# Six homes for the weight sums from the first chunk on, a later copy of the plain weights, and other places for the scaling of H on VectorE

## The chip, the core and the metric

The kernel runs on one core of a Trainium2 chip. The metric is the device time of one execution in microseconds, as a median of several runs. TensorE multiplies, VectorE and ScalarE evict and transform, GpSimd adds weight sums and reduces over partitions, and SyncE's queue issues most of the transfers.

## What is computed

Two blocks with residuals over 64 batches of 64 x 512 values; each batch chooses a mixing matrix and an adapter by its number:

```python
y  = einsum('bct,bcd->bdt', x, mix_w[mix_idx])            # mix over channels
x1 = x + (silu(y @ gate_w.T * gate_s) * (y @ up_w.T * up_s)) @ down_w.T * down_s
H  = x1 @ W.T + scalings[ad] * (x1 @ A[ad].T) @ Bm[ad].T  # adapter
q_x = clip(round(H / s)) * s,   s = max(|H| of the token) / 127
q_w = ternary(weight),  alpha = mean(|weight|)
out = x1 + q_x @ q_w.T + bias
```

The weights gate_w, up_w and down_w hold whole numbers; the kernel tests that they and sums of them fit a shorter float form and has a slower path if they don't.

## The kernel before

The tokens are worked through in 8 chunks of 512 (8 batches each). Everything is kept transposed: 128 of the 512 features on the partitions, tokens along the free side. The 1408 hidden features are 11 tiles of 128. A float32 operand is split in a high and a low part, and each product is two or three matmuls.

Chunk 0 loads the weights and tests them. Chunk 1 runs the plain way, `chunk(1)`: for each tile four gate and four up weights by high and low part, and a down product two tiles later. In its middle (at tile `H_AT` = 3) it computes the adapter products and H of chunk 0, and at tile `FFN_AT` = 7 the quantised product of chunk 0. Chunks 2 to 7 run `fast_chunk`: the gate and up products of two tiles (a slot; six slots, one of a single tile) are made from seven products of sums of blocks instead of eight plain ones. Within chunk c, H of chunk c-1 is computed after slot 1 and its quantised product within slot 4. Chunks 2 to 6 are a loop, chunk 7 is written out with a tail of its own.

The seven products need sums of weight blocks. GpSimd computes them in chunk 0 and 1 as 22 halves, four additions each (`sum_half`). A half is written to one of six homes of 128 x 512: two of the tile `sums` (homes 4, 5) and four of `w_stage` (homes 0 to 3). From there ScalarE's queue copies it to the DRAM tensor `prep` (`keep_sums`), and VectorE tests it (`test_sums`). GpSimd uses a home again when the half in it before is tested and its copy has landed. `w_stage` has other uses: home 2 is `xa` (the adapter's product), homes 0 and 1 are `deq`, home 0 also serves `make_mask`, home 3 a block of y. `SUM_HOMES` lists the home of each half, `SUMS_AT` the tiles at which later halves are kept and tested, and `SUMS_FIRST` how many halves GpSimd computes ahead of its reduction of the maxima of H (`max_all`).

`prep` also takes plain gate and up weights, two DRAM to DRAM copies of 2816 and 1408 KB on SyncE's queue. Behind them on that queue stand, in this order: the rows and mixing matrices of chunk 2 (`load_mix(2)`), the adapters of chunk 1 (`load_own(1)`, eight pieces of three transfers), the stores of chunk 0 (`store(0)`), the columns of chunk 1 (`load_cols`), and three loads of `prep` into `ffn0` (`load_part(0, True)`, `(0, False)`, `(1, True)`), without which the slots of chunk 2 can't begin. A queue works in order and a wait holds all that is behind it.

H is quantised on VectorE: maxima, scale, reciprocal, then for each of two pairs of row blocks three steps (`quantise_step(n, pair, 0..2)`: scaling 128 x 1024, clipping, rounding to bf16 `q`). `ffn_tile` on TensorE waits for pair 0 at its first two matmuls and for pair 1 at the third.

The order on each engine is the order of the code; semaphores alone hold engines back.

Of the kernel before, what the change touches and what calls it, by code (L numbers as in the profile page):

```python
# [24 lines left out]
ALU = mybir.AluOpType  # L25
# [15 lines left out]
def adaln_ffn_kernel(nc, x_rows, x_cols, mix_idx, adapter_idx, mix_w, ffn0_w, vectors,  # L41
# [26 lines left out]
    SUMS_AT = {2: (5, 6), 5: (14,), 6: (15, 16), 7: (17, 18, 19), 8: (20,), 9: (21,)}  # L68
    SUMS_FIRST = 14
# [37 lines left out]
    with ExitStack() as ctx:  # L107
# [290 lines left out]
        def of_tile(i):  # L398
            for tiles in SLOTS:
                if i in tiles:  # L400
                    j = tiles.index(i)
                    return gated[:, :, j * W:(j + 1) * W], (j if len(tiles) == 2 else LAG)
# [29 lines left out]
        SUM_HOMES = (4, 5, 3, 4, 5, 3, 0, 1, 4, 5, 3, 0, 1, 4, 5, 3, 2, 4, 5, 3, 2, 4)  # L432
# [16 lines left out]
        def _(sp):  # L449
# [107 lines left out]

            sp.dma_start(prep[:, :, 0:2, :].rearrange("p i x t -> p i (x t)"), ffn0_w[:, :, 0, :]).then_inc(a_kept, 16)
# [89 lines left out]
        def _(pe):  # L648
# [294 lines left out]
            def fast_chunk(c, last, exact):  # L943
# [42 lines left out]
                late = downs(c, by_tile(SLOTS[4]), (0, 0, 1, 1, 6) if last else (2, 1, 2, 2, 1))  # L986
                slot(c, 5, exact, late, last)
                if last:
                    for m in range(KD):
                        for i in SLOTS[5]:  # L990
                            down_one(c, i, m, exact)
# [146 lines left out]
        def _(act):  # L1138
# [44 lines left out]
            def chunk(c):  # L1183
                for half in (3, 4):
                    keep_sums(half)
                silu(c, 0, False)
                hid_high(c, 0, False)
                x1_high(c - 1)
                for i in range(1, TILES):
                    if i == H_AT:  # L1190
                        keep_sums(7)
                        xa_high(c - 1)
                        for half in (8, 9, 10, 11):
                            keep_sums(half)
                        for m in range(KD):
                            copy_h((c - 1) * KD + m + 1, m, bank[H_BANKS[m]][:], slice(0, TOK))
                            if m in (1, 2):
                                keep_sums(11 + m)
                    for half in sums_at(i):
                        keep_sums(half)  # L1200
                    if i == TILES - 1:
                        keep_block(FAST, 0, True)
                        keep_block(FAST, 1, True)
                        operand_high(FAST, 0, True)
                        keep_block(FAST, 2, True)
                        keep_block(FAST, 3, True)
                        operand_high(FAST, 1, True)
                    silu(c, i, False)
                    if not at_end(c, i):
                        hid_high(c, i, False)  # L1210
# [42 lines left out]
            def fast_hid_high(c, i):  # L1253
# [4 lines left out]
                if s == 0:  # L1258
                    act.wait_ge(down_tile, c * (TILES - 1))
                    act.wait_ge(acc_done, c * KD)  # L1260
                elif slot < LAG:
                    before = [t for t in range(i) if of_tile(t)[1] == slot][-1]
                    act.wait_ge(down_tile, c * (TILES - 1) + before + 1)
                else:
                    act.wait_ge(down_tile, c * (TILES - 1))
# [131 lines left out]
            for half in range(3):  # L1397
# [35 lines left out]
        def _(dve):  # L1433
# [224 lines left out]
            def chunk(c):  # L1658
                for half in (3, 4):
                    test_sums(half)  # L1660
                hidden(c, 0, False)
                x1(c - 1)
                hid_low(c, 0)
                x1_low(c - 1)
                for i in range(1, TILES):
                    if i == H_AT:
                        test_sums(7)
                        xa_mask(c - 1, (bank[XA_BANK],))
                        xa_low(c - 1)
                        for half in range(8, SUMS_FIRST):  # L1670
                            test_sums(half)
                        h_max(c - 1, every)
# [27 lines left out]
            def fast_chunk(c, last):  # L1700
# [35 lines left out]
                fast_hidden(c, 2, 0)  # L1736
                fast_hid_low(c, SLOTS[2][0])
                fast_hid_low(c, SLOTS[2][1])
                up_sum(c, 3, 1)
                quantise_step(n, 0, 0, every)  # L1740
# [3 lines left out]
                quantise_step(n, 0, 1, every)  # L1744
                quantise_step(n, 0, 2, every)
# [41 lines left out]
                fast_hidden(c, 5, 0)  # L1787

# [37 lines left out]
            for i in range(TILES):  # L1826
# [19 lines left out]
                if i == 8:  # L1846
# [5 lines left out]
                    dve.wait_ge(alpha_done, 2)  # L1852

                    dve.tensor_scalar(q_stage[:], q_stage[:], wsum[:, 3:4], 1.0, ALU.mult, ALU.min
                                      ).then_inc(qw_step, 1)
                if i == 9:
                    dve.wait_ge(qw_step, 1)
                    dve.tensor_scalar(q_stage[:], q_stage[:], -1.0, ROUND, ALU.max, ALU.add).then_inc(qw_step, 1)
                    dve.wait_ge(qw_step, 2)
                    dve.tensor_scalar(qw[:], q_stage[:], -ROUND, None, ALU.add).then_inc(qw_done, 1)  # L1860
# [3 lines left out]
            test_sums(2)  # L1864
            make_mask()
# [36 lines left out]
        def _(pool):  # L1902
# [26 lines left out]
            def sum_half(half):  # L1929
# [14 lines left out]
                elif home < 2:  # L1944
                    pool.wait_ge(mask_step, 9)
                elif home == 2:
                    pool.wait_ge(xa_lo_done, 1)
                    pool.wait_ge(xa_top_done, 1)
# [67 lines left out]
```

## Time and profile before

| | us |
|---|---|
| median of 3 runs | 671.08 (671.03 to 672.24) |
| profiled execution | 671.76 |
| its span | 669.9 |
| TensorE busy | 645.6 (96%) |
| VectorE busy | 458.6 (68%) |
| ScalarE busy | 296.2 (44%) |
| GpSimd busy | 68.6 (10%) |

The chain that ended last is made up of TensorE for 84%, VectorE for 8%, time without a seen cause 3%, DMA 2%. Chunk 0 takes the span to 71 us, chunk 1 to 159 us; then each chunk takes 79.7 us, and the tail begins at about 633 us. Busy time on TensorE is taken up to modelled ends of matmuls: a matmul of 512 columns stands with 0.39 us, while such matmuls follow each other every 0.23 us. A wait that the profile shows is therefore about 0.16 us shorter than what it costs.

### The profile page before, as it was taken

The numbers are of one execution on the slowest core, as the hardware profiler recorded it, in microseconds if no ns is written. First come the engines' busy times: TensorE is split into PE (matmuls) and PEld (weight loads), VectorE is DVE, ScalarE is ACT, GpSimd is POOL, SyncE is SP. The second block draws the span as 40 slices with busy tenths as digits, with TensorE's granted clock in tenths as the row PEclk, the third lists the DMA queues.
The fourth block names the chain that finished last, engine by engine and source line by source line (L and its number), as shares of the span: only waits on it lengthen the run. The fifth ranks groups of instructions, "written<-read, shape, count | busy, mean of one in ns | idle before, by whom it ended". The sixth has DMA issues, their size and how long they took to land.

```text
span 669.9 us, 14130 instructions
## 1 busy us (share of the span) xinstructions
PE 645.6 (96%) x4772; PEld 554.5 (83%) x4772; DVE 458.6 (68%) x676; ACT 296.2 (44%) x535; POOL 68.6 (10%) x123
## 2 busy tenths in 40 slices
PE   7999999999999999999999999999999999999986
PEld 4888877678987899978989799887998789997875
DVE  3877886776738775578736877378773877557566
ACT  3663232116533564336634366244753356433351
POOL 2103734730010000100001000010001000010000
PEclk7999999999999999999999999999999999999998
DMA  7685788687309982298714995078940887228502
GB/s 247 218 325 159 159 250 272 124 275 267 116 9 246 269 285 88 76 243 284 242 48 133 242 317 177 23 198 233 330 131 4 224 237 262 97 75 232 135 2 64
DMA packets 121304, 122.61 MB, mean 183 GB/s; under 512 B 76818, under 2 KB 86946, under 8 KB 121010
## 3 DMA queue, kind: packets, MB, share of 16 engines
q1 hardware_dynamic: 114722, 115.44, 57.9%
q10 hardware_dynamic: 6448, 6.62, 2.9%
q8 instruction: 23, 0.38, 0.2%
q14 instruction: 15, 0.12, 0.1%
q0 software_dynamic: 96, 0.05, 0.0%
HBM read 106.61 MB, written 19.79 MB: 189 GB/s over the span
## 4 chain that ended last, share of the span: by engine, by line
PE 84%; DVE 8%; issue 3%; DMA 2%; ACT 1%; SPq 1%; POOL 1%; ACTq 0%; DVEq 0%; POOLq 0%
PE banks L889 31%; PE accs L704 21%; PE banks L704 9%; PE banks L755 3%; PE banks L756 3%; PE banks L757 3%; PE banks L795 3%; PE banks L654 2%; PE banks L767 2%; DVE h L1594 1%; DVE h L1591 1%; DMA prep<-w_stage 1%; PE banks L1058 1%; PE banks L787 1%; PE banks L786 1%
## 5 line engine op out<-in xcount | busy, mean ns | idle before, releaser
L704 PE MATMUL accs<-hid_hi,ffn 128*128 128x512 f32 x352 | 139.2, 395 | 0.9 <-DVE hid_lo L1462 0.9
L704 PE MATMUL accs<-hid_lo,ffn 128*128 128x512 f32 x352 | 138.6, 394 | 0.0
L889 PEld LDWEIGHTS banks<-ffn 128*128 128x128 f32 x792 | 103.7, 190 | 6.9
L889 PE MATMUL banks<-ffn 128*128 128x256 f32 x792 | 107.7, 284 | 0.0
L889 PEld LDWEIGHTS banks<-y_lo,ffn 128*128 128x128 f32 x528 | 70.0, 188 | 10.8 <-ACT hid L1242 6.5
L889 PE MATMUL banks<-y_lo,ffn 128*128 128x256 f32 x528 | 77.1, 286 | 0.6 <-ACT hid L1242 0.5
L1249 ACT ACTIVATE gated<-banks,vecs 128x256 f32<-128x256 f32 x132 | 56.2, 473 | 47.5 <-PE banks L889 45.3
L1462 DVE SCALAR_TENSOR_TENSOR hid_lo<-gated,vecs,hid_hi 128x512 fp32r<-128x512 f32 x68 | 49.5, 750 | 40.2 <-ACT hid_hi L1266 40.2
L704 PEld LDWEIGHTS accs<-hid_hi,ffn 128*128 128x128 f32 x352 | 66.4, 189 | 11.8 <-DVE hid_lo L1462 1.8
L704 PEld LDWEIGHTS accs<-hid_lo,ffn 128*128 128x128 f32 x352 | 66.5, 189 | 9.0
L889 PE MATMUL banks<-y_hi,ffn 128*128 128x256 f32 x528 | 70.6, 285 | 0.3 <-ACT banks L1236 0.3
L889 PEld LDWEIGHTS banks<-y_hi,ffn 128*128 128x128 f32 x528 | 66.8, 191 | 3.1 <-ACT banks L1236 1.3
L704 PE MATMUL banks<-y_hi,ffn 128*128 128x512 f32 x168 | 65.6, 390 | 0.9 <-DVE w_stage L1608 0.9
L704 PE MATMUL banks<-y_lo,ffn 128*128 128x512 f32 x168 | 65.4, 389 | 0.0
L1266 ACT ACTIVATE hid_hi<-gated,vecs 128x512 fp32r<-128x512 f32 x68 | 46.8, 716 | 36.4 <-DVE gated L1479 35.9
L1242 ACT ACTIVATE hid<-banks 128x512 f32<-128x512 f32 (+1 forms) x72 | 40.5, 563 | 45.7 <-PE banks L889 44.5
L1479 DVE TENSOR_TENSOR gated<-hid,gated 128x512 f32<-128x512 f32 (+1 forms) x72 | 46.2, 642 | 18.5 <-ACT gated L1249 16.9
L1906 POOL PARTITION_ALL_REDUCE per_token<-per_token x7 | 12.5, 1789 | 440.4 <-DVE per_token L1572 434.3
L1473 DVE TENSOR_TENSOR hid<-banks,hid 128x512 f32<-128x512 f32 (+1 forms) x72 | 45.9, 638 | 9.4 <-PE banks L889 6.5
L755 PE MATMUL banks<-x_hi,w_hi 128*128 128x512 f32 x112 | 43.9, 392 | 1.4 <-ACT h L1167 1.4
L1236 ACT ACTIVATE banks<-banks 128x512 f32<-128x512 f32 (+1 forms) x36 | 19.7, 546 | 58.0 <-PE banks L889 58.0
L756 PE MATMUL banks<-x_lo,w_hi 128*128 128x512 f32 x112 | 43.8, 391 | 0.0
(182 smaller groups left out, 950.6 us busy)
## 6 DMA issues: line engine op xcount, KB each, us to landing
ffn<-prep SPq DMA_DIRECT2D x30, 1024.0 KB, 6.2
ffn<-prep SPq DMA_DIRECT2D x30, 768.0 KB, 4.8
xc<-x_cols SPq DMA_DIRECT2D x32, 256.0 KB, 5.2
b_own<-b_split SPq DMA_DIRECT2D x128, 64.0 KB, 3.0
out<-xc SPq DMA_DIRECT2D x32, 256.0 KB, 2.3
xr<-x_rows SPq DMA_DIRECT2D x7, 1024.0 KB, 8.3
a_own<-a_split SPq DMA_DIRECT2D x64, 64.0 KB, 3.9
xc<-ffn_w SPq DMA_DIRECT2D x4, 768.0 KB, 4.3
```

Of the source, the lines that this page charges most:

```text
L704: mm = pe.matmul(psum, lhs[k][exact], part if exact else part.bitcast(F32), start=first and k == 0 and part is hi[k], stop=last and k == n ...
L755: pe.matmul(psum, whi, hi, start=first, stop=False)
L756: pe.matmul(psum, whi, lo, start=False, stop=False)
L757: return pe.matmul(psum, wlo, hi, start=False, stop=last)
L795: mm = pe.matmul(psum, qw[:, k, m * P:(m + 1) * P], q[:, k, toks], start=(k == 0), stop=(k == KD - 1))
L889: mm = pe.matmul(psum[:, j * W:(j + 1) * W], w if exact else w.bitcast(F32), y if exact else y.bitcast(F32), start=first and j == 0 and k ...
L1242: act.activation(parts[half][:, width(s)], bank[SUM_BANK][:, width(s)], ACT.Copy).then_inc(part_kept, 1)
L1249: mm = act.activation(gates[half][:, cols], bank[P0_BANK if half == 0 else SUM_BANK][:, cols], ACT.Silu, scale=gs[:, i:i + 1])
L1266: act.activation(halves(hid_hi[:, slot, :]), of, ACT.Copy, scale=us[:, i:i + 1]).then_inc(hid_hi_done, 1)
L1462: dve.scalar_tensor_tensor(out=halves(hid_lo[:, slot, :]), in0=of, scalar=us[:, i:i + 1], in1=halves(hid_hi[:, slot, :].bitcast(F32)), op0 ...
L1473: dve.tensor_tensor(parts[half][:, width(s)], bank[UP_BANK][:, width(s)], parts[half][:, width(s)], ALU.add).then_inc(hid_done, 1)
L1479: dve.tensor_tensor(gates[half][:, width(s)], parts[half][:, width(s)], gates[half][:, width(s)], ALU.mult).then_inc(hid_done, 1)
```

## The change

- Chunk 1's halves use all six homes from the start (`SUM_HOMES`), 18 instead of 14 halves come ahead of the maxima, and their copies and tests stand at other places on ScalarE and VectorE; the later halves come at tiles 7 to 9. The mask of the adapters is made in chunk 0, and the three large steps on the ternary weight move from chunk 0 into chunk 1 (`ternary_weights`).
- SyncE waits for 18 halves ahead of the copies of plain weights.
- In each fast chunk the three scaling steps of pair 0 stand further ahead on VectorE.
- The last tile's operand goes to the third buffer of `hid_hi` and `hid_lo` instead of the second, and in the last chunk two more down products come ahead of the last product, and the closing down products run in another order.

```diff
-    SUMS_AT = {2: (5, 6), 5: (14,), 6: (15, 16), 7: (17, 18, 19), 8: (20,), 9: (21,)}
-    SUMS_FIRST = 14
+    SUMS_AT = {7: (18, 19), 8: (20,), 9: (21,)}
+    SUMS_FIRST = 18
...
-                    return gated[:, :, j * W:(j + 1) * W], (j if len(tiles) == 2 else LAG)
+                    return gated[:, :, j * W:(j + 1) * W], (LAG if len(tiles) == 1 or i == TILES - 1 else j)
...
-        SUM_HOMES = (4, 5, 3, 4, 5, 3, 0, 1, 4, 5, 3, 0, 1, 4, 5, 3, 2, 4, 5, 3, 2, 4)
+        SUM_HOMES = (4, 5, 3, 1, 2, 0, 4, 5, 3, 1, 0, 4, 5, 3, 1, 0, 4, 5, 3, 2, 4, 5)
...
+            sp.wait_ge(half_summed, 4 * SUMS_FIRST)
             sp.dma_start(prep[:, :, 0:2, :].rearrange("p i x t -> p i (x t)"), ffn0_w[:, :, 0, :]).then_inc(a_kept, 16)
...
-                late = downs(c, by_tile(SLOTS[4]), (0, 0, 1, 1, 6) if last else (2, 1, 2, 2, 1))
+                late = downs(c, by_tile(SLOTS[4]), (0, 0, 2, 2, 4) if last else (2, 1, 2, 2, 1))
...
-                    for m in range(KD):
+                    for ms in ((0, 1), (2, 3)):
                         for i in SLOTS[5]:
-                            down_one(c, i, m, exact)
+                            for m in ms:
+                                down_one(c, i, m, exact)
...
-                for half in (3, 4):
+                for half in (4, 5, 6):
                     keep_sums(half)
                 silu(c, 0, False)
+                keep_sums(7)
                 hid_high(c, 0, False)
                 x1_high(c - 1)
...
+                for m in range(KD):
+                    copy_h((c - 1) * KD + m + 1, m, bank[H_BANKS[m]][:], slice(0, TOK))
+                    if m in (1, 2):
+                        for half in (11 + 2 * m, 12 + 2 * m):
                             keep_sums(half)
+                keep_sums(17)
+                for i in range(H_AT, TILES):
...
+                dve.wait_ge(sums_kept[2], 16)
+                xa_mask(c - 1, (bank[XA_BANK],))
+                test_sums(10)
+                xa_low(c - 1)
+                hidden(c, 2, False)
+                hid_low(c, 2)
+                for half in (11, 12, 13):
+                    test_sums(half)
+                ternary_weights()
+                for half in range(14, SUMS_FIRST):
+                    test_sums(half)
+                dve.wait_ge(qw_done, 1)
+                h_max(c - 1, every)
...
                 fast_hidden(c, 2, 0)
+                quantise_step(n, 0, 0, every)
                 fast_hid_low(c, SLOTS[2][0])
+                quantise_step(n, 0, 1, every)
                 fast_hid_low(c, SLOTS[2][1])
                 up_sum(c, 3, 1)
-                quantise_step(n, 0, 0, every)
+                quantise_step(n, 0, 2, every)
                 fast_hidden(c, 3, 1)
                 up_sum(c, 3, 0)
                 fast_hidden(c, 3, 0)
-                quantise_step(n, 0, 1, every)
-                quantise_step(n, 0, 2, every)
                 quantise_step(n, 1, 0, every)
...
+            def ternary_weights():
+                dve.wait_ge(alpha_done, 2)
+                dve.tensor_scalar(q_stage[:], q_stage[:], wsum[:, 3:4], 1.0, ALU.mult, ALU.min).then_inc(qw_step, 1)
+                dve.wait_ge(qw_step, 1)
+                dve.tensor_scalar(q_stage[:], q_stage[:], -1.0, ROUND, ALU.max, ALU.add).then_inc(qw_step, 1)
+                dve.wait_ge(qw_step, 2)
+                dve.tensor_scalar(qw[:], q_stage[:], -ROUND, None, ALU.add).then_inc(qw_done, 1)
```

VectorE's queue in a fast chunk, from the last product of the hidden values of slot 2 on, before (register instructions left out; `hid_lo` is the low part of a tile's hidden values, `h` and `q` are the steps of quantising):

```order
L1479 TENSOR_TENSOR gated<-hid,gated 128x512
L1462 SCALAR_TENSOR_TENSOR hid_lo<-gated,vecs,hid_hi 128x512
L1473 TENSOR_TENSOR hid<-banks,hid 128x256
L1591 TENSOR_TENSOR h<-h,per_token 128x1024
L1479 TENSOR_TENSOR gated<-hid,gated 128x256
L1473 TENSOR_TENSOR hid<-banks,hid 128x256
L1479 TENSOR_TENSOR gated<-hid,gated 128x256
L1594 TENSOR_SCALAR h<-h 128x1024
L1598 TENSOR_SCALAR q<-h 128x1024
L1591 TENSOR_TENSOR h<-h,per_token 128x1024
L1594 TENSOR_SCALAR h<-h 128x1024
L1598 TENSOR_SCALAR q<-h 128x1024
```

The same stretch of VectorE's queue in the changed kernel:

```order
L1489 TENSOR_TENSOR gated<-hid,gated 128x512
L1601 TENSOR_TENSOR h<-h,per_token 128x1024
L1472 SCALAR_TENSOR_TENSOR hid_lo<-gated,vecs,hid_hi 128x512
L1604 TENSOR_SCALAR h<-h 128x1024
L1472 SCALAR_TENSOR_TENSOR hid_lo<-gated,vecs,hid_hi 128x512
L1483 TENSOR_TENSOR hid<-banks,hid 128x256
L1608 TENSOR_SCALAR q<-h 128x1024
L1489 TENSOR_TENSOR gated<-hid,gated 128x256
L1483 TENSOR_TENSOR hid<-banks,hid 128x256
L1489 TENSOR_TENSOR gated<-hid,gated 128x256
L1601 TENSOR_TENSOR h<-h,per_token 128x1024
L1604 TENSOR_SCALAR h<-h 128x1024
```

All three steps of pair 0 now stand ahead of slot 3's last sum and product; behind these only pair 1's three steps are left.

VectorE's queue in chunk 1, from tile 2's low part to the maxima of H, before (`inexact` is a test of a half):

```order
L1456 TENSOR_TENSOR hid_lo<-hid,hid_hi 128x512
L1511 TENSOR_REDUCE inexact<-w_stage 128x1
L1547 TENSOR_TENSOR w_stage<-banks,mask 128x512
L1521 TENSOR_TENSOR xa_rest<-w_stage,xa_hi 64x512
L1511 TENSOR_REDUCE inexact<-sums 128x1 x2
L1511 TENSOR_REDUCE inexact<-w_stage 128x1 x3
L1511 TENSOR_REDUCE inexact<-sums 128x1
L1557 TENSOR_REDUCE per_token<-h 128x512
```

The same place in the changed kernel, from tile 1's low part to the ternary weight:

```order
L1466 TENSOR_TENSOR hid_lo<-hid,hid_hi 128x512
L1521 TENSOR_REDUCE inexact<-w_stage 128x1 x2
L1557 TENSOR_TENSOR w_stage<-banks,mask 128x512
L1521 TENSOR_REDUCE inexact<-w_stage 128x1
L1531 TENSOR_TENSOR xa_rest<-w_stage,xa_hi 64x512
L1460 SCALAR_TENSOR_TENSOR hid<-banks,vecs,gated 128x512
L1466 TENSOR_TENSOR hid_lo<-hid,hid_hi 128x512
L1521 TENSOR_REDUCE inexact<-sums 128x1 x2
L1521 TENSOR_REDUCE inexact<-w_stage 128x1
L1811 TENSOR_SCALAR per_token<-per_token,wsum 128x2048
L1813 TENSOR_SCALAR per_token<-per_token 128x2048
L1815 TENSOR_SCALAR qw<-per_token 128x2048
```

The adapter's mask product stands ahead of tile 2 now, and four more tests and the maxima follow the ternary weight.

SyncE's queue around the copies of plain weights, before:

```order
L488 DMA b_own<-b_split 16x1024
L558 DMA prep<-ffn_w 1408x512
L559 DMA prep<-ffn_w 1408x256
L451 DMA xr<-x_rows 128x4x512 [waits mix_done]
L338 DMA mixw<-mix_w 64x64
L479 TENSOR_LOAD ad_i [waits h_done]
```

And in the changed kernel:

```order
L489 DMA b_own<-b_split 16x1024
L560 DMA prep<-ffn_w 1408x512 [waits half_summed]
L561 DMA prep<-ffn_w 1408x256
L452 DMA xr<-x_rows 128x4x512 [waits mix_done]
L338 DMA mixw<-mix_w 64x64
L480 TENSOR_LOAD ad_i [waits h_done]
```

The order is the same; the wait for 72 additions (18 halves) is new, and all that follows stands behind it.

## Rows read from the trace of the kernel before

**Rows 1.** Waits: engine, line, releaser: us in total, times, longest

```profile
PE banks L795 <- DVE q L1598: 7.9, 7, 1.2
```

**Rows 2.** One fast chunk: start:end, us, busy us of each engine, clock, DMA

```profile
239.15:318.88 79.73, 78.57 (x623) 69.34 (x622) 54.34 (x81) 37.66 (x72) 1.78 (x1) 1.00 0.62 186
```

**Rows 3.** Chain that ended last, a fast chunk: start, us, what

```profile
290.92 0.44 DVE hid L1473
...
291.81 0.62 DVE h L1594
...
293.06 1.23 DVE h L1591
...
294.31 0.71 DVE h L1594
...
295.04 0.70 DVE q L1598
```

**Rows 4.** Timeline of TensorE, same chunk: start, us, instruction, [idle before, releaser]

```profile
294.02 0.61 PE L795 MATMUL banks<-q,qw 128*128 128x512 bf16 x2
295.79 0.61 PE L795 MATMUL banks<-q,qw 128*128 128x512 bf16 x2 [1.16 <-DVE q L1598]
```

**Rows 5.** Timeline of VectorE, same chunk, slots 2 and 3

```profile
284.73 0.69 DVE L1479 TENSOR_TENSOR gated<-hid,gated 128x512 f32<-128x512 f32 x1
286.29 0.75 DVE L1462 SCALAR_TENSOR_TENSOR hid_lo<-gated,vecs,hid_hi 128x512 fp32r<-128x512 f32 x1 [0.87 <-ACT hid_hi L1266]
287.95 0.75 DVE L1462 SCALAR_TENSOR_TENSOR hid_lo<-gated,vecs,hid_hi 128x512 fp32r<-128x512 f32 x1 [0.91 <-ACT hid_hi L1266]
...
290.12 0.43 DVE L1479 TENSOR_TENSOR gated<-hid,gated 128x256 f32<-128x256 f32 x1
```

**Rows 6.** Timeline of TensorE, chunk 1: all its waits

```profile
98.23 0.36 PE L786 MATMUL banks<-xa_hi,b_own 128*128 128x256 f32 x1 [0.98 <-DVE xa_rest L1521]
...
104.05 0.50 PE L755 MATMUL banks<-x_hi,w_hi 128*128 128x512 f32 x1 [1.41 <-ACT h L1167]
...
130.68 3.20 PE L795 MATMUL banks<-q,qw 128*128 128x512 bf16 x14 [0.90 <-DVE q L1598]
134.80 0.50 PE L704 MATMUL banks<-y_hi,ffn 128*128 128x512 f32 x1 [0.93 <-DVE w_stage L1608]
```

**Rows 7.** Timeline of GpSimd, end of chunk 0 and chunk 1

```profile
66.56 1.44 POOL L1954 TENSOR_TENSOR sums<-ffn,sums 128x128 f32<-128x128 f32 x1
...
99.32 0.46 POOL L1949 TENSOR_TENSOR w_stage<-ffn 128x128 f32<-128x128 f32 x1 [10.25 <-DMA prep<-w_stage]
```

**Rows 8.** Timeline of VectorE, same stretch

```profile
66.20 1.48 DVE L1858 TENSOR_SCALAR per_token<-per_token 128x2048 f32<-128x2048 f32 x1
...
91.58 0.69 DVE L1456 TENSOR_TENSOR hid_lo<-hid,hid_hi 128x512 fp32r<-128x512 f32 x1 [0.70 <-ACT hid_hi L1163]
92.19 1.27 DVE L1511 TENSOR_REDUCE inexact<-w_stage 128x1 f32<-128x512 uint16 x2
```

**Rows 9.** Timeline of SyncE's queue, chunk 1: start and us of the issue

```profile
88.65 0.62 SPq L558 DMA_DIRECT2D prep<-ffn_w  x1
...
90.30 8.65 SPq L451 DMA_DIRECT2D xr<-x_rows  x1
...
112.10 0.59 SPq L481 DMA_DIRECT2D a_own<-a_split  x1
...
132.45 0.32 SPq L488 DMA_DIRECT2D b_own<-b_split  x1
...
142.90 2.14 SPq L576 DMA_DIRECT2D ffn<-prep  x3
```

**Rows 10.** Timeline of TensorE: the first two products of chunk 2

```profile
158.94 2.07 PE L889 MATMUL banks<-ffn 128*128 128x256 f32 x16
```

**Rows 11.** Transfers from 40 to 165 us: issue, count, KB, median us to landing

```profile
ffn<-prep SPq DMA_DIRECT2D x3, 1024.0 KB, 7.8
```

**Rows 12.** Timeline of ScalarE, tail: the last tile's high part

```profile
636.29 0.72 ACT L1266 ACTIVATE hid_hi<-gated,vecs 128x512 fp32r<-128x512 f32 x1 [0.49 <-PE accs L704]
```

More of the change, by code:

```diff
@@ L1183, in chunk @@
             def chunk(c):
-                for half in (3, 4):
+                for half in (4, 5, 6):
                     keep_sums(half)
                 silu(c, 0, False)
+                keep_sums(7)
                 hid_high(c, 0, False)
                 x1_high(c - 1)
[L1189 to L1193, printed above, removed]
+                for half in (8, 9):
+                    keep_sums(half)
+                silu(c, 1, False)
+                silu(c, 2, False)
+                hid_high(c, 1, False)
+                xa_high(c - 1)
+                for half in (10, 11, 12):
+                    keep_sums(half)
+                hid_high(c, 2, False)
+                for m in range(KD):
+                    copy_h((c - 1) * KD + m + 1, m, bank[H_BANKS[m]][:], slice(0, TOK))
+                    if m in (1, 2):
+                        for half in (11 + 2 * m, 12 + 2 * m):
                             keep_sums(half)
[L1195 to L1198, printed above, removed]
+                keep_sums(17)
+                for i in range(H_AT, TILES):
                     for half in sums_at(i):
@@ L1260, in fast_hid_high @@
                     act.wait_ge(acc_done, c * KD)
-                elif slot < LAG:
+                elif slot < LAG or i == TILES - 1:
                     before = [t for t in range(i) if of_tile(t)[1] == slot][-1]
@@ L1396, in _ @@
                         act.activation(w_hi[:, k, :], w_stage[:, k, :], ACT.Copy).then_inc(w_hi_done, 1)
-            for half in range(3):
+            for half in range(4):
                 keep_sums(half)
@@ L1658, in chunk @@
             def chunk(c):
-                for half in (3, 4):
-                    test_sums(half)
+                test_sums(6)
                 hidden(c, 0, False)
+                test_sums(7)
                 x1(c - 1)
@@ L1664, in chunk @@
                 x1_low(c - 1)
[L1665 to L1672, printed above, removed]
+                hidden(c, 1, False)
+                hid_low(c, 1)
+                for half in (8, 9):
+                    test_sums(half)
[9 more added lines that the diff above has]
+                for half in range(14, SUMS_FIRST):
+                    test_sums(half)
+                dve.wait_ge(qw_done, 1)
+                h_max(c - 1, every)
+                for i in range(H_AT, TILES):
                     if i == FFN_AT:
@@ L1851, in _ @@
                     dve.reciprocal(wsum[:, 3:4], wsum[:, 2:3]).then_inc(alpha_done, 1)
-                    dve.wait_ge(alpha_done, 2)
-                    dve.tensor_scalar(q_stage[:], q_stage[:], wsum[:, 3:4], 1.0, ALU.mult, ALU.min
-                                      ).then_inc(qw_step, 1)
                 if i == 9:
[L1857 to L1860, printed above, removed]
+                    make_mask()
             for half in (0, 1):
@@ L1863, in _ @@
             y_low(1, banks)
-            test_sums(2)
-            make_mask()
+            for half in range(2, 6):
+                test_sums(half)
             chunk(1)
@@ L1943, in sum_half @@
                     pool.wait_ge(sums_kept[home], homes_kept(home, half))
-                elif home < 2:
+                    if home == 2:
+                        pool.wait_ge(xa_lo_done, 1)
+                        pool.wait_ge(xa_top_done, 1)
+                elif home == 0:
                     pool.wait_ge(mask_step, 9)
-                elif home == 2:
-                    pool.wait_ge(xa_lo_done, 1)
-                    pool.wait_ge(xa_top_done, 1)
                 pool.tensor_tensor(s1, u1, u2, ALU.add).then_inc(half_summed, 1)
```

## The prediction

> **What bounds the kernel now.** The list of waits comes first: TensorE waits in total 7.9 us for the quantised values, seven times, at most 1.2 us each [rows 1]. Then the busy times of one fast chunk: TensorE is busy 78.57 of 79.73 us [rows 2], so 1.16 us are open, and the timeline shows that they are one wait: two matmuls on pair 0 of `q` start at 294.02, the third, which needs pair 1, at 295.79 with 1.16 us idle ahead of it [rows 4]. A matmul of this width follows the last one after 0.23 us, so the third could have come at 294.02 + 0.46 = 294.48; the wait costs 1.31 us. The chain that ended last runs there over VectorE's queue [rows 3]. In chunk 1 TensorE has four waits, 0.98, 1.41, 0.90 and 0.93 us [rows 6], for the adapter's low part, for a copied bank of H, for `q`, for the first dequantised tile. Together 4.22, and 4.9 us with the 0.16 us that modelled ends hide in each. So TensorE is the bound, and what a gap costs is what it costs the kernel.
>
> **The fast chunks.** Behind slot 3's last sum (290.92) and product, the chain does pair 0's clip (from 291.81, 0.62 us on the chain) and rounding (0.61 with the gap to 293.06), then scaling 1.23, clip 0.71 and rounding 0.70 of pair 1 [rows 3]. In the change pair 0's three steps are ahead of that sum, so pair 1's scaling begins at 291.81: 291.81 + 1.23 + 0.02 + 0.71 + 0.03 + 0.70 = 294.50, with the issue's 0.05 294.55 against 295.79. The gain is 1.24 us a chunk; TensorE's own time was 294.48, so 0.07 us of waiting stay. Do the steps cost something where they go? Pair 0's scaling begins when slot 2's last product ends, 284.73 + 0.69 = 285.42, where VectorE now idles 0.87 us for ScalarE [rows 5]. At 1.23 less the overlap of 0.08 it ends at about 286.57, so the first low part begins 0.3 us later than 286.29. The clip (0.69) ends at about 287.9, and the second low part begins at 287.95 anyway, after 0.91 us of idling [rows 5]. The rounding (0.69) falls between the next sum, which ends at about 289.0, and the product at 290.12 [rows 5]. I take these at nothing: they lie in idle time, and TensorE shows no wait for low parts there. If that cover were gone the first low part's 0.3 us would be paid, 1.8 us over six chunks. Six chunks run this code (five in the loop, one behind it): 6 x 1.24 = **7.4 us**, bounds 5.6 and 7.9 (6 x 1.31).
>
> **Chunk 1, the path to H.** The mask of the adapters leaves its start and the three ternary steps come in, about 1.4 us each (the row has 1.48 [rows 8]), but behind the adapter's low part. That part now needs only tile 1's low part (91.58 [rows 8]), two tests, the mask product and one test ahead of it, and ends at about 94.4; TensorE asks for it at 97.2 [rows 6]. The first of these waits goes. The second was ScalarE standing behind a half that GpSimd computed late, since that waited 10.25 us for a copy to land [rows 7]. With six homes and SyncE's big copies held back, the halves kept ahead of the first two banks (10 to 12) are long done. It goes too. H then comes 2.7 us earlier, and VectorE does not stand behind half 14 between the two quantising pairs any more, so `q` (at about 125.2 by the same durations) is ahead of TensorE's need at 126.5, and the first dequantised tile ahead of its reader. I take all four waits as gone: **4.9 us**, bounds 2.7 (the first two alone) and 4.9. A new wait of up to 0.3 us is possible at the chunk's start, where ScalarE issues a fourth copy ahead of the high parts of y; I take 0.
>
> **Chunk 1, SyncE's new wait.** This gives the gain back. In the row SyncE issues the copies of plain weights at 88.65 [rows 9]; now it waits for half 17, the 18th. When is that done? VectorE ends tile 1's low part at about 91.2 (1 us ahead of the row's 92.27, as the mask is gone) and then does ten instructions of about 0.63 (tests: 1.27 for two [rows 8]) and one wait of 0.70 like the row's: 98.2. Then the ternary steps to 102.4. Half 15 waits for the copy of half 10 from home 0, issued behind `xa_hi` at about 93.7; with 3 us to land GpSimd begins it at 96.7 and ends at 98.5 (four additions of 0.46 [rows 7]). Half 16's additions meet the ternary steps: beside such a step of 1.48 us an addition took 1.44 instead of 0.46 [rows 7, 8]. So three additions last as long as the three steps, and half 16 ends at about 103.1, half 17 at 104.9. **The wait ends at about 105**, bounds 102 (no meeting) and 115 (one more wait like the 10.25).
>
> By the Trainium skill, "SBUF — State Buffer", Who interferes with whom, the port pair that VectorE and GpSimd share is locked for a whole instruction by whichever issues first, and the other blocks. Then additions would also hold VectorE, the three steps would last up to 3 x 0.46 longer and everything behind would come 1.4 us later, at 663.9 instead of the 662.5 below; the row's 1.48 us was measured beside additions, so I add nothing.
>
> What is queued behind: rows and matrices of chunk 2, adapters of chunk 1, stores, columns, then the loads of the first slots. Before, 112.10 - 88.65 = 23.5 us went from the copies to the adapters, 8.65 of it the issue of the rows held up by the copies; the adapters took from 112.10 to 132.8, 20.7 us, bound by issues [rows 9]. Then 10.1 us to the load at 142.90, mostly waits for results, which will be ready now; without them eight issues of about 0.55, 4.4 us (estimate). The 23.5 is at most that, and at least about 13 if nothing is held up (without the 8.25 that the rows' issue took too long and 2 us on the matrices). I take 20.4, near the row: the same copies stand ahead, with about three halves' copies beside them instead of five. So the load is issued at 105 + 20.4 + 20.7 + 4.4 = 150.5, and lands 7.8 us later [rows 11], at 158.3. TensorE's first product of chunk 2 stood at 158.94 [rows 10] and would be ready at 158.94 - 4.9 = 154.0. It waits 4.3 us, and of the 4.9 us **0.6** are left. Bounds: no wait (load at 143), or 8 us more.
>
> **The tail.** The last tile's high part waits 0.49 us for TensorE to be done with the second buffer [rows 12]; with the third it doesn't. Two down products are done ahead of the last product, which so starts 0.47 us later, but not all of that is on the path, as VectorE was busy until 0.3 us after it. By laying the same durations again, the eight closing products end about **0.6 us** earlier; bounds -0.3 and 1.0.
>
> **Sum.** 7.4 + 0.6 + 0.6 = 8.6 us, against the profiled execution 671.76 - 8.6 = 663.2. That execution lies 0.7 above the median, so for the median 671.08 - 8.6 = **662.5**.
>
> **Rivals.**
> - *No wait for weights*: SyncE is quicker, the load is out by 146. For it: stores and columns go without waiting, and GpSimd may be early. Then chunk 1 gives 4.9: 671.08 - 7.4 - 4.9 - 0.6 = 658.2.
> - *A longer wait than I forecast*: half 17 at 108 to 113, so 3 to 8 us more: 666 to 670.
> - *Slower*: half 17 stands behind one more copy that lands as late as that of the 10.25 us wait. With its end at 116 the load lands at 169.3, TensorE waits 15.3 us, and the time is 671.08 - 12.9 + 15.3 = 673.5. It is slower by over 0.2% (1.3 us, about what can be told from no change) from 115 on. Against it: the copies that made that wait long are exactly the ones held back.
> - *The scaling moves and nothing is gained*: the low parts or another wait in slot 4 take the 1.24 us back. Then 671.08 - 1.2 = 669.9. Against it: VectorE is idle in three places there, and the first dequantising is 1 us ahead of its reader.
>
> **How the numbers follow.** Forecast 0.50 (661 to 666), no wait 0.25 (657.3 to 661), longer wait 0.10, slower 0.07, nothing from scaling 0.08. The range of 8 in 10 is 657.3 to 668.0: the low end has no wait and 7.9 + 4.9 + 1.0 us, the high end a wait 5.5 us longer; it leaves out slower, nothing from scaling, and some of the longer waits. Faster by over 0.2%: 0.50 + 0.25 + 0.10 + half of the last, 0.89; within 0.2% 0.04; slower 0.07.
>
> **What would show it.** In the profile after: fast chunks of about 78.5 instead of 79.7 us and no wait of TensorE for `q` over 0.2; none of the four waits in chunk 1; the issue of the plain copies at about 105; a wait of TensorE of some 4 us ahead of chunk 2's first product, released by the load from `prep`. The prediction is wrong if fast chunks keep their length, if that wait isn't there, or if it is over 10 us.

## The result and the profile after

The changed kernel takes 667.15 us (median of 5 runs, 666.49 to 668.27); the kernel before took 672.11 in the same session (5 runs). The ratio is 0.9929, 95% interval 0.991 to 0.9947: 5.0 us faster where 8.6 were forecast. Against the 671.08 from which the forecast started it is 3.9; the time of 667.15 lies inside the forecast range of 657.3 to 668.0, near its slow end. The profiled execution took 667.39 with a span of 665.6, against 671.76 and 669.9 before, so the two traces have to account for 4.3 us.

The list of TensorE's waits (engine, line, releaser: us in total, times, longest) has no `q` of the fast chunks any more [rows 1], and one new long wait at its head:

```profile
PE banks L891 <- DMA ffn<-prep: 6.1, 1, 6.1
PE accs L706 <- DVE hid L1460: 0.7, 1, 0.7
```

A fast chunk takes 78.40 us instead of 79.73, and TensorE is busy for all of it but 0.07 [rows 2]. Here is that chunk's line of the table by windows, and the weight loads of the first matmuls on `q` from the timeline:

```profile
297.14:375.54 78.40, 78.33 (x620) 69.36 (x620) 54.26 (x80) 37.65 (x73) 1.78 (x1) 1.00 0.62 191
```

```profile
296.71 0.11 PEld L797 LDWEIGHTS banks<-q,qw 128*128 128x128 bf16 x2
297.14 0.12 PEld L797 LDWEIGHTS banks<-q,qw 128*128 128x128 bf16 x2 [0.32 <-DVE q L1608]
```

Pair 1 of `q` is now 0.43 us behind pair 0; before it was 1.77 [rows 4]. All of chunk 1's four waits are gone [rows 6]. In their place the timeline of TensorE shows these rows:

```profile
71.24 0.47 PE L706 MATMUL accs<-hid_hi,ffn 128*128 128x512 f32 x1 [0.66 <-DVE hid L1460]
...
154.48 0.39 PE L706 MATMUL banks<-y_lo,ffn 128*128 128x512 f32 x1
160.97 3.78 PE L891 MATMUL banks<-ffn 128*128 128x256 f32 x16 [6.10 <-DMA ffn<-prep]
164.55 2.94 PE L891 MATMUL banks<-y_hi,ffn 128*128 128x256 f32 x16
167.33 0.39 PE L706 MATMUL accs<-hid_hi,ffn 128*128 128x512 f32 x1
```

TensorE is done with chunk 1 at 154.48 + 0.23 = 154.71, 4.2 us ahead of 158.94 [rows 10], and then stands still for 6.3 us until the load from `prep` is there. The first product after that takes 3.78 us where it took 2.07 [rows 10]. The table by windows of 1 us says why; its columns are start:end, length, busy us of TensorE, its weight loads, VectorE, ScalarE, GpSimd, then TensorE's granted clock as a share, the DMA engines' share and GB/s:

```profile
158.00:159.00 1.00, 0.00 (x0) 0.00 (x0) 0.00 (x0) 0.00 (x0) 0.00 (x0) 1.00 0.98 364
159.00:160.00 1.00, 0.00 (x0) 0.00 (x0) 0.00 (x0) 0.00 (x0) 0.00 (x0) 0.85 1.04 411
160.00:161.00 1.00, 0.03 (x1) 0.04 (x1) 0.00 (x0) 0.00 (x0) 0.00 (x0) 0.50 1.01 409
...
165.00:166.00 1.00, 1.00 (x6) 1.00 (x6) 1.00 (x2) 0.34 (x1) 0.00 (x0) 0.50 0.93 272
166.00:167.00 1.00, 1.00 (x9) 1.00 (x8) 0.17 (x1) 0.42 (x1) 0.00 (x0) 0.73 0.93 346
167.00:168.00 1.00, 1.00 (x8) 0.90 (x7) 0.28 (x1) 1.00 (x4) 0.00 (x0) 1.00 0.60 235
```

While TensorE stood still, its granted clock fell to 0.50, the lower of its two levels (1.2 of 2.4 GHz), and it is back at 1.00 only in the row from 167 on, although work began again at 160.97. From the first product's start to the next down product it is 6.36 us here (160.97 to 167.33); in a run without the wait (e2, below) it is 4.43, by these rows of TensorE's timeline:

```profile
156.22 2.07 PE L893 MATMUL banks<-ffn 128*128 128x256 f32 x16
...
160.65 0.40 PE L708 MATMUL accs<-hid_hi,ffn 128*128 128x512 f32 x1
```

So the fall costs 1.9 us on top of the wait.

Where the load was held shows in SyncE's queue [rows 9] (start and us of the issue), in the waits of that queue from 85 to 172 us, and in the chain that ended last, which runs over that queue here:

```profile
104.51 0.62 SPq L560 DMA_DIRECT2D prep<-ffn_w  x1
...
106.15 6.96 SPq L452 DMA_DIRECT2D xr<-x_rows  x1
...
125.72 0.59 SPq L482 DMA_DIRECT2D a_own<-a_split  x1
...
145.36 0.32 SPq L489 DMA_DIRECT2D b_own<-b_split  x1
145.73 1.89 SPq L494 DMA_DIRECT2D out<-xc  x4
147.98 4.15 SPq L464 DMA_DIRECT2D xc<-x_cols  x4
152.46 1.41 SPq L578 DMA_DIRECT2D ffn<-prep  x3
```

```profile
SPq L464 <- DMA out<-xc: 2.8, 4, 1.9
```

```profile
147.16 4.63 DMA out<-xc
151.81 0.33 SPq L464
152.13 0.06 issue
152.46 8.19 DMA ffn<-prep
160.66 0.32 issue
160.97 6.52 PE banks L891 x32
```

The wait for half 17 ends at 104.5, the adapters go out from 125.7 to 145.7, and then 6.7 us pass before the load is issued: a column load can't be issued until the store of the same tile of `xc` has landed, and the last store lands 4.63 us after its issue. The four column loads wait 2.8 us in total for that. The load itself takes 8.19 us.

### The profile page after: what moved, and what is told of

It is laid out like the page before. It is cut to its first block, busy times and chain, and to the rows that moved or that the text cites. A ratio compares the mean times of both kernels' runs of the same rounds, so it can differ in the third digit from the quotient of the medians.

```text
span 665.6 us, 14124 instructions
## 1 busy us (share of the span) xinstructions
PE 645.6 (97%) x4765; PEld 556.9 (84%) x4772; DVE 455.8 (68%) x676; ACT 295.8 (44%) x535; POOL 70.0 (11%) x123
## 4 chain that ended last, share of the span: by engine, by line
PE 83%; SPq 6%; DVE 3%; DMA 2%; issue 2%; POOL 2%; ACT 1%; ACTq 0%; DVEq 0%
PE banks L891 34%; PE accs L706 21%; PE banks L706 5%; PE banks L757 3%; PE banks L758 3%; PE banks L759 3%; PE banks L797 3%; PE banks L656 2%; PE banks L769 2%; SPq L338 1%; DMA ffn<-prep 1%; SPq L452 1%; PE banks L1061 1%; PE banks L789 1%; PE banks L788 1%
## 5 line engine op out<-in xcount | busy, mean ns | idle before, releaser
L891 PEld LDWEIGHTS banks<-ffn 128*128 128x128 f32 x792 | 105.3, 193 | 13.3 <-issue 6.5
L891 PE MATMUL banks<-ffn 128*128 128x256 f32 x792 | 109.5, 287 | 6.1 <-DMA ffn<-prep 6.1
```

What stands on the lines that cost most here:

```text
L891: mm = pe.matmul(psum[:, j * W:(j + 1) * W], w if exact else w.bitcast(F32), y if exact else y.bitcast(F32), start=first and j == 0 and k ...
```

## The experiments

Ratios are to the kernel before on the same chip, with their 95% intervals. L numbers belong to each run's own kernel. The kernel before took 672.11 us beside the changed kernel and 671.29 to 671.44 beside the experiments, so a difference in us between the changed kernel and an experiment can be up to 0.8 us too large, and the ratios are the better measure.

**e1: SyncE's wait taken out of the changed kernel.**

```diff
-            sp.wait_ge(half_summed, 4 * SUMS_FIRST)
```

> The changed kernel without SyncE's wait for 18 halves: the copies of plain weights go out at about 88 us again. Theory (the wait holds back the rows, the adapters and the first loads of chunk 2 from prep; TensorE idles 6.1 us for the load and then runs at the lower clock): no wait ahead of chunk 2's first product, no fall of the clock there, so up to 6.3 + 1.9 = 8.2 us less than the changed kernel, 659; a part comes back, 0 to 4 us, if the copies of the halves land late again and ScalarE or VectorE stand behind GpSimd in chunk 1. Rival (chunk 1 lost its gain to the work moved onto VectorE, and TensorE would idle anyway): still within 1 us of the changed kernel.

660.36 us, 0.984 (0.9815 to 0.9864). The copies go out at 89, the load is in time, and TensorE's timeline has no wait for it and no slow product there. But GpSimd has one of its long waits back:

```profile
156.25 2.07 PE L890 MATMUL banks<-ffn 128*128 128x256 f32 x16
```

```profile
101.41 0.46 POOL L1969 TENSOR_TENSOR w_stage<-ffn 128x128 f32<-128x128 f32 x1 [5.20 <-DMA prep<-w_stage]
```

With that wait GpSimd's additions end 3.2 us later than in the changed kernel, and TensorE waits 1.23 us for `q` in chunk 1. So the wait that the change adds for SyncE does what it was put there for (GpSimd has no such wait in the changed kernel, and 10.25 us before [rows 7]), but costs some 6 us (by the ratios) to 6.8 us more than that is worth.

**e2: rows and matrices of chunk 2 ahead of the wait.** The wait stays, and its copies; only what doesn't depend on them goes out first (`steady(1, True)` leaves the same loads out at their old place).

```diff
+            sp.wait_ge(mix_done, 2 * KD)
+            load_mix(2)
             sp.wait_ge(half_summed, 4 * SUMS_FIRST)
...
-            steady(1, False)
+            steady(1, True)
```

> The changed kernel with the rows and mixing matrices of chunk 2 issued on SyncE's queue ahead of the wait for 18 halves instead of behind the copies. Theory: the queue is quicker by the 11 to 12 us of the matrices and part of the rows' 7 us behind the wait, the adapters start at about 113 instead of 126, the first load of prep is out by 143 and lands by 152, ahead of 154.7; no wait, no fall of the clock: 8.2 us less than the changed kernel, 659. It should also keep the four waits of chunk 1 away, so it is at or below the kernel without the wait. Rival (VectorE's work): no gain.

659.94 us, 0.9823 (0.9799 to 0.9846): the fastest kernel here, 1.1% ahead of the changed one. The load is issued at 145.70 instead of 152.46, and the first product of chunk 2 starts without a wait at 156.22, at the full clock. A wait of 0.89 us for `q` at 129.16 is new; e9 goes after it.

**e3: TensorE kept at work during its wait.** 26 matmuls whose result no one reads are added ahead of chunk 2; the wait for the load stays.

```diff
+                    pe.wait_ge(silu_done, 2 * TILES)
+                    pe.wait_ge(y_kept, 4)
+                    for _ in range(26):
+                        pe.matmul(bank[P0_BANK][:], w_hi[:, 0, 0:P], w_hi[:, 0, :], start=True, stop=True)
```

> The changed kernel with 26 matmuls on stored weights, whose results nobody reads, between chunk 1 and chunk 2: 5.9 us at full clock, inside the wait for the load. Theory: the load lands at the same time, but TensorE's granted clock stays at 1.00, and the first products of chunk 2 take 2.07 us again instead of 3.78: 1.9 us less than the changed kernel, 665.2. Rival (those products are slow for another reason, such as transfers that fill the same buffers): they stay at 3.8 us, and the time does not change.

665.52 us, 0.991 (0.9887 to 0.9933): 1.6 less than the changed kernel in us, though it does more work, but by the ratios only about 1.3, with intervals that overlap. The time alone doesn't show the gain; TensorE's timeline does:

```profile
154.34 6.05 PE L1041 MATMUL banks<-w_hi 128*128 128x512 f32 x26
160.54 2.17 PE L891 MATMUL banks<-ffn 128*128 128x256 f32 x16
162.86 2.18 PE L891 MATMUL banks<-y_hi,ffn 128*128 128x256 f32 x16 [0.16 <-ACT banks L1250]
```

The product still starts at 160.54 (160.97 in the changed kernel), since the load is issued only 0.24 us earlier, but it takes 2.17 us and the clock stays at 1.00. The next down product follows after 4.34 us (at 164.88) instead of 6.36. The DMA engines' share is 1.01 to 1.03 there as in the changed kernel, so it isn't the transfers beside it that made the product slow. This parts the loss into the wait and the clock's fall.

**e4 and e7: the scaling of H alone, and the rest alone.** e4 is the kernel before with only the three moved lines of `quantise_step`; e7 is the changed kernel with these three at their old places.

```diff
+                quantise_step(n, 0, 0, every)
                 fast_hid_low(c, SLOTS[2][0])
+                quantise_step(n, 0, 1, every)
                 fast_hid_low(c, SLOTS[2][1])
                 up_sum(c, 3, 1)
-                quantise_step(n, 0, 0, every)
+                quantise_step(n, 0, 2, every)
...
-                quantise_step(n, 0, 1, every)
-                quantise_step(n, 0, 2, every)
```

> The kernel before with only the three scaling steps of pair 0 moved as in the change. Theory: each of six chunks is 1.3 us shorter and nothing else moves: 8.0 us less than before. Rival (the fast chunks of the changed kernel are shorter because of what comes ahead of them, or of the third buffer): less than half of it.

> The changed kernel with the three scaling steps at their old places: all of the change but that. Theory: 8.0 us more than the changed kernel, 675.2, so 3 to 4 us slower than the kernel before; the fast chunks are 79.7 us again. Rival (the parts help or hinder each other): off by more than 1.5 us from that.

e4 took 662.71, 0.9872 (0.9849 to 0.9895), 8.6 us less than before; e7 took 674.92, 1.0049 (1.0034 to 1.0065), 3.5 more than the 671.4 of before. Together that is -5.1, the change's -5.0. The weight load of pair 1 in e4, and chunk 2's first product in e7:

```profile
292.20 0.11 PEld L795 LDWEIGHTS banks<-q,qw 128*128 128x128 bf16 x2 [0.32 <-DVE q L1598]
```

```profile
160.45 3.78 PE L891 MATMUL banks<-ffn 128*128 128x256 f32 x16 [5.49 <-DMA ffn<-prep]
```

One part of the change is worth more than all of it, and the other makes the kernel slower on its own.

**e5 and e8: the wait moved by two halves, to 16 and to 20.**

```diff
-            sp.wait_ge(half_summed, 4 * SUMS_FIRST)
+            sp.wait_ge(half_summed, 4 * 16)
```

(e8 has 20 in the place of 16.)

> The changed kernel with SyncE's wait for 16 halves instead of 18. In its trace half 15 was done at 97.9 us, half 17 at 104.5. Theory: all that stands behind the wait moves 6.6 us ahead, the first load of prep is issued at 145.9 and lands at 154.3, TensorE is ready at 154.7: no wait, no fall of the clock, 6.3 + 1.9 = 8.2 us less than the changed kernel, 659.0. And since the halves up to the 16th are not slowed by the big copies, the wait for q that stands in the kernels with no wait (1.23) and with the rows first (0.89) should be under 0.3. Rival (the time of the load hangs on the transfers, not on when the queue lets them go): the wait ahead of chunk 2 stays over 3 us.

> The changed kernel with SyncE's wait for 20 halves. In its trace half 19 was done at 130.5 us, 26 later than half 17. Theory: what is behind the wait comes 26 us later; the mixing products ahead of chunk 2 wait first (for matrices that land at about 155 instead of being there by 147), then chunk 2's first product waits until about 187: 26 us more than the changed kernel, 693, of which the fall of the clock is as large as before (about 2 us) or a little more. Rival (only part of the queue's delay reaches TensorE): under 20 us more.

e8 took 685.36 in its one run, where 693 were expected. Its copies go out at 124.50, 20.0 us later than in the changed kernel (I had put half 19 at 130.5, 26 later), the load at 172.07, and TensorE waits 23.95 us: 18.2 us more in the time for copies that go out 20.0 us later. Nearly all of that delay on the queue reaches TensorE. e5 took 662.55, 0.9866 (0.9843 to 0.9889), 3.5 more than expected. The load is in time there (first product at 158.59, no wait), but another wait comes out, for `q` in chunk 1:

```profile
129.99 4.71 PE L797 MATMUL banks<-q,qw 128*128 128x512 bf16 x14 [2.64 <-DVE q L1608]
```

The 14 matmuls take 4.71 us instead of 3.20 [rows 6]; the granted clock is 0.50 from 130 to 133. `q` is late because GpSimd's maximum over all starts at 114.33 here, 2.0 us later than in the changed kernel, though VectorE's row maximum ends 0.2 earlier (109.74). That was not in my account, and I had expected less of this wait, not more.

**e6: e5, with the constants of chunk 0 made later.** The four constants that VectorE makes at the end of the mask are made later, behind the low part of y and the tests of halves 2 to 5.

```diff
+            def make_constants():
                 dve.wait_ge(mask_step, 9)
                 dve.tensor_scalar(ident[:], ident_i[:], 0, None, ALU.is_equal).then_inc(const_done, 1)
...
             for half in range(2, 6):
                 test_sums(half)
+            make_constants()
```

> As the kernel that waits for 16 halves, and the four constants (two identity matrices, ones, the rounding constant; 1.0 us on VectorE) made behind the low parts of y instead of right behind the mask. Theory: in the changed kernel the mask and the constants hold the last hidden values of chunk 0 by 1.3 us, and TensorE waits 0.66 (0.82 with the modelled end) at 71.2 us ahead of the mixing products of chunk 1. With 1.0 us less there the wait is gone: 0.8 us less than with 16 halves, 658.2. Rival (the low parts of y, which come next, take it back): no difference.

663.03 us, 0.9863 (0.9837 to 0.9889): no gain over e5, a miss. The wait of 0.66 us at 71.24 is gone, so the work that came into chunk 0 with the mask does cause it; but `q` is no earlier (TensorE waits 2.40), and what is gained ahead of it is lost there.

**e9 and e10: the copies behind GpSimd's maximum.** e9 is e2 with one more wait ahead of the copies. e10 is e9 with the three loads from `prep` and the waits ahead of them (`first_loads`) right behind the adapters, ahead of stores and columns; only the call is shown.

```diff
             sp.wait_ge(half_summed, 4 * SUMS_FIRST)
+            sp.wait_ge(amax_all_done, 1)
```

```diff
                 load_own(c)
+                if c == 1:
+                    first_loads()
                 store(c - 1)
```

> e2 (rows and mixing weights ahead of SyncE's wait), and the two big copies also wait for GpSimd's maximum over all of chunk 1. Question: why q is late in chunk 1 of e1, e2, e5 and e6. VectorE's row maximum ends at 109.7 to 110.7 in e2, e5 and e8, but GpSimd's maximum over all starts 0.23 us later in e8, where no copy is under way then, and 3.32 (e2), 4.59 (e5) and 2.40 (after) later where the copies are under way. Theory: transfers of the copies make it late; with the copies behind it, it starts within 0.6 us of the row maximum's end and TensorE's wait for q at 129 (0.89 in e2) is gone. Rival: it is late because of what GpSimd did before it (the additions that end 2 us earlier): it stays 2 to 4 us late. Price on the other side by the theory: copies 5.0 us later than e2's 105.99, so the load of chunk 2's product is issued near 150.7 instead of 145.70, lands near 158.9, TensorE waits about 3.6 us: 659.94 - 0.9 + 3.6 = 662.6. If the adapters do not shift with the copies: 659.0.

> e9, and SyncE issues the three loads of chunk 2's products right behind the adapters, ahead of the four stores and four column loads. By the theory of e9 the load is issued 6.0 us earlier than in e9 (stores 139.72 to load 145.70 in e2), near 144.7, lands near 153: no wait ahead of chunk 2 and none for q: 659.0. Rival: stores and columns now come behind the loads and are held up by them, so that VectorE's addition into xc near 162 waits: 660 to 662.

GpSimd's timeline at that maximum in the changed kernel, e2, e5, e8, e9 and e10 (in this order) shows its idle time since its last addition. Where VectorE's row maximum was the last thing that the profile saw it wait for, that is named as the releaser:

```profile
112.31 1.80 POOL L1927 PARTITION_ALL_REDUCE per_token<-per_token  x1 [7.82 <-issue]
```

```profile
113.98 1.80 POOL L1929 PARTITION_ALL_REDUCE per_token<-per_token  x1 [8.01 <-issue]
```

```profile
114.33 1.80 POOL L1927 PARTITION_ALL_REDUCE per_token<-per_token  x1 [10.05 <-issue]
```

```profile
109.95 1.80 POOL L1927 PARTITION_ALL_REDUCE per_token<-per_token  x1 [5.82 <-DVE per_token L1567]
```

```profile
111.49 1.80 POOL L1930 PARTITION_ALL_REDUCE per_token<-per_token  x1 [5.89 <-DVE per_token L1570]
```

```profile
110.73 1.80 POOL L1934 PARTITION_ALL_REDUCE per_token<-per_token  x1 [5.82 <-DVE per_token L1574]
```

Both theories were half right. From its last addition to the reduction GpSimd takes 5.8 to 6.0 us where the two big copies come later, or have landed by 2 us into that time (before 6.02, e1 5.81, e4 6.00, e8, e9, e10); with the copies on the way it takes 7.4 to 10.05 (after, e2, e5; e3 7.43, e6 9.17, e7 7.55). That the row maximum isn't what sets the 5.8 us shows in e1, where it had ended 1.3 us before the reduction began. In e9 and e10 the wait for `q` is gone. But e9 took 666.72, 0.9924 (0.9903 to 0.9944), 4.1 more than expected: I had left out the reduction's own 1.80 us, the copies go out at 113.36, the load at 153.43, and TensorE waits 6.68 us, with its clock at 0.50 again. e10 took 660.53, 0.9842 (0.9825 to 0.9858), 1.5 more than expected and within the 660 to 662 of its rival, though not by the addition into `xc` that the rival names. Chunk 2's first product starts 2.0 us earlier than in e2, at 154.25; then the next loads, now behind stores and columns, are late (the column loads wait 7.9 us for stores there):

```profile
170.90 1.21 PE L898 MATMUL banks<-y_lo,ffn 128*128 128x256 f32 x8 [1.16 <-DMA ffn<-prep]
```

e1, e2 and e10 can't be told apart (their intervals overlap); all three are ahead of the kernel before and of the changed one.

## Why the change gained less than predicted

The figures are from the two profiled executions, whose spans differ by 4.3 us.

| step | forecast us | measured us | measured from |
|---|---|---|---|
| fast chunks | -7.4 | -7.9 | first weight load of `q` in chunk 2: 214.33, after 218.33, +4.0; third in chunk 7: 614.63, after 610.71, -3.9 |
| chunk 1's four waits | -4.9 | -4.2 | ready at 154.71 instead of 158.94 |
| wait for the load | +4.3 | +6.3 | 154.71 to 160.97 |
| clock | 0 | +1.9 | 6.36 against 4.43 in e2 |
| tail | -0.6 | -0.4 | from that weight load to the end: 55.27, after 54.89 |
| sum | -8.6 | -4.3 | spans 669.9, after 665.6 |

The sum is off by 4.3 us. Two terms hold 3.9 of them: the wait for the load, 2.0 too small, and the clock, put at nothing, 1.9. The other three nearly cancel (0.7 and 0.2 less, 0.5 more).

- **Fast chunks: right, and a little more.** Pair 1 costs 1.3 us a chunk less, and the three steps of pair 0 cost nothing where they now are: TensorE has no wait for low parts in the fast chunks ahead of the tail. e4 shows it alone. Of its 8.6 us, 8.0 are from here (6 x 1.34). Its trace, 9.0 us shorter, is 0.96 ahead at chunk 2 already, out of chunks 0 and 1, which the edit doesn't touch: by so much two traces can differ without a cause in the edit.
- **The four waits: gone as forecast,** but a wait at the chunk's start, 0.66 and the 0.16 that modelled ends hide, came in. VectorE makes the mask and its constants at 66 to 70 us now, ahead of the hidden values that TensorE needs at 71. I had looked at what the mask's move frees in chunk 1, and not at who waits behind it in chunk 0. In the changed kernel it cost nothing in the end, since the wait for the load came after it. That the wait for `q` is gone is in part luck. I had `q` at about 125.2, ahead of TensorE's need at 126.5; pair 1 was ready at 127.55, when TensorE's third matmul on `q` was due (127.14 + 0.46), so with nothing to spare, and in e1, e2, e5 and e6 this wait is back. What I hadn't in the sum is the 7.82 us that GpSimd stood idle ahead of its maximum (e9). Rows of VectorE and of TensorE's weight loads in the changed kernel:

```profile
126.72 0.83 DVE L1608 TENSOR_SCALAR q<-h 128x1024 bf16<-128x1024 f32 x1
```

```profile
127.61 2.71 PEld L797 LDWEIGHTS banks<-q,qw 128*128 128x128 bf16 x14 [0.59 <-DVE q L1608]
```

- **SyncE's new wait: the step that failed, by its size.** The mechanism was right, and most of its clock times: wait over at 104.51 (forecast 105), adapters from 125.72 (125.4) to 145.7 (146.1). The failed number is the last of the queue: stores and columns, 4.4 us as eight issues without waits, took 6.7, because a column load waits for a store to land. I had argued that their waits for results would be over, which held for results and not for the store itself, which is only just issued. With 0.4 us more for the load and 0.3 from its landing to TensorE, less the 0.4 that the queue was ahead at the end of the adapters, the first product came 2.7 us later than forecast.
- **The clock: not priced at all, the second step that failed.** I took the work behind the wait at its old length, without a reason. It measured 1.9 us (6.36 against 4.43). e3 shows the cause: with TensorE kept at work and the wait left in, the same stretch takes 4.34 us.
- **The tail** was right in sign: the last tile's high part waits no more for TensorE, but TensorE then waits 1.28 us for one low part.
- **Port.** By the Trainium skill, "SBUF — State Buffer", Who interferes with whom, in VectorE's two-port modes whichever engine issues first has the port pair for the whole instruction and the other blocks, which might have held VectorE. I added nothing for that; in which mode the ternary steps run no run here shows. In the changed kernel three additions take 1.44 to 1.45 us beside the three ternary steps of 1.51, 1.37 and 1.37, where one of [rows 8] had 1.48: GpSimd is held, as forecast, by about 1.0 us an addition. VectorE is held too, but by little. In e1 GpSimd stands idle from 96.2 to 101.41, and the first two steps, alone there, take 1.28 and 1.23 us: 0.4 us less together than beside additions. The 1.4 us that I had worked out for the rule of the Trainium skill did not come. Timeline rows of GpSimd and VectorE, the last pair from e1:

```profile
98.86 1.45 POOL L1973 TENSOR_TENSOR sums<-ffn 128x128 f32<-128x128 f32 x1
100.27 1.44 POOL L1975 TENSOR_TENSOR sums<-ffn,sums 128x128 f32<-128x128 f32 x1
```

```profile
98.48 1.51 DVE L1811 TENSOR_SCALAR per_token<-per_token,wsum 128x2048 f32<-128x2048 f32 x1
100.03 1.37 DVE L1813 TENSOR_SCALAR per_token<-per_token 128x2048 f32<-128x2048 f32 x1
```

```profile
98.91 1.28 DVE L1810 TENSOR_SCALAR per_token<-per_token,wsum 128x2048 f32<-128x2048 f32 x1
100.23 1.23 DVE L1812 TENSOR_SCALAR per_token<-per_token 128x2048 f32<-128x2048 f32 x1
```

Of the rivals, "no wait" is what e1 and e2 make of the change by one edit: 660.4 and 659.9, against 658.2 worked out. The time of 667.15 falls into the 666 to 670 of "a longer wait than I forecast", but not by its cause: half 17 was done at 104.5, not at 108 to 113. The slower rival is right in what a late half costs (e8, one run), but its start, half 17 at 115 or later, did not come about. "The scaling moves and nothing is gained" is refuted by e4.

## What to carry to other kernels

When a wait is put on a queue, walk that queue to the last transfer that the bottleneck needs, and ask of each entry not only when its data is ready but whether it waits for a transfer issued just ahead of it; then move everything that doesn't need the wait in front of it (e2: three lines, some 7 us). Price a gap on TensorE as the gap plus the slower stretch behind it. And time the parts of a change apart: here one part gave 8.6 us and the rest took 3.5 of them back.

## What the runs showed of the hardware

- **TensorE's clock during a wait.** The granted clock fell to 0.50 while TensorE stood still for `prep` (waits of 6.10 us in the changed kernel, 5.49 in e7, 6.68 in e9, 23.95 in e8) and in e5 already at a wait of 2.64 us for `q`. The wait ahead of chunk 2 made its first product 3.78 us long instead of 2.07 in the changed kernel, e7 and e8 alike, and 3.77 in e9. The whole stretch to the next down product took 6.36 us in the changed kernel, 5.92 in e7 and 5.75 in e8, so the fall cost 1.3 to 1.9 us. It fell at different points of the idle time (in e8 it is still 1.00 from 159 to 160, with TensorE idle since 156), and I take no rule from these few.
- **GpSimd between additions and a reduction.** At least 5.8 us pass in every run here. The Trainium skill, "GPSIMD Engine Reference", Instruction dispatch, gives approximately 6 us for loading the code of a kernel at its first call. The six runs with 5.81 to 6.02 us agree in size; that the time goes into code isn't shown by any run here. The 7.43 to 10.05 us beside the copies are more than the Trainium skill gives; how the copies lengthen it stays open.
- **Issues behind big copies.** SyncE's issue of the rows of chunk 2 takes 6.96 us behind the two copies, and 0.42 ahead of them in e2; there the adapters' first transfer takes the place, with 6.58. The hold-up goes with the place behind the copies, not with the transfer.
